# Self messages of an attention edge stage: softmax weights read from a copy in PSUM

## Chip, cores and metric

The kernel runs on one core of one Trainium2 chip. The metric is its time on the device in microseconds, median of three runs.

Engines by their names in the profile: PE is TensorE (matmul; PEld its weight loads), DVE is VectorE, ACT is ScalarE, POOL is GpSimd, SP is SyncE, which only issues transfers. SBUF and PSUM are the core's two on-chip memories with 128 partitions each; PSUM has eight banks of 512 float32 values per partition.

## The reference

A graph network over 12500 nodes and 212500 given edges (sorted by destination, each node's loop among them), then a mixture-of-experts block. What matters here is the attention layer, which is computed twice, with 4 heads of 64 features:

```
h       = (x @ W).reshape(n, 4, 64)
e       = leaky_relu(alpha_s[src] + alpha_d[dst])        # per head
w       = exp(e - emax[dst]);   att = w / segment_sum(w, dst)
out     = segment_sum(att[:, :, None] * h[src], dst)
```

The reference adds one more loop edge to every node. Its message to itself is w(own) * h(own), where w(own) is a number per node and head. The kernel treats these self messages apart from the listed edges.

## The kernel before

**Layout.** All node features stand in SBUF in `K["feat"]`, 128 partitions x 100 windows x 264 values (98 windows hold nodes). Of the 264 values 0 to 255 are the 4 x 64 features, 256 to 259 (`FEAT:ROW`) the source terms, later the own weights, and the last four the destination terms. A copy of the rows with features and source terms lies in HBM as `gat_table`.

**Stages.** Edge tables, input layer, first edge stage (no attention, prefix `gcn_`), batch norm, then for each of two attention layers: input product and table, `build_attention` (ranges, softmax shifts, the nodes' own weights, which L1121 writes to `feat[..., FEAT:ROW]`), `build_edges` (the messages, prefix `gat_`), `build_batch_norm`; then routing, experts and the sum at the end.

**The edge stage.** `build_edges` sets up the buffers and one program per engine. The program for edges whose groups fall into two neighbouring windows (`fast_edges`, the one that runs here) handles NG = 416 groups of 512 edges, each in CH = 4 pieces of 128, in rings of RING = 4 slots. Per group:

- ScalarE copies the group's indices to a slot (L726), and scales two small tables (L734).
- GpSimd issues four indirect transfers (L707) that gather 4 x 128 rows from the table in HBM to a slot of the ring. It waits for the indices, and from the fifth group on until the message made from the slot's former rows is there (`rows_used`, which is `msg_made`).
- SyncE sends a row of destination numbers to all partitions (L716), three groups ahead of its use.
- VectorE builds two one-hot matrices (L801, L802), sums the look-up result (L811), makes the logits (L814 to L816, L814 waits for the gathered rows), the messages (L824: rows times weights, where ScalarE has put the weights in a PSUM bank, `ps_rel` or `ps_as`, L742), and adds finished sums to `feat` (L790, twice).
- TensorE looks up destination terms (L756) and sums messages by destination (L771).

`pace` writes the order on an engine by leads: VectorE does in each turn the message of group t+1, the sum of t-1, the logits of t+2 and the one-hot matrices of t+3; TensorE the sums of t+1 and the look-up of t+3. All engines start the block together, each with a load of the flag that picks the program.

**Around the change.** VectorE alone has work ahead of that program. It copies a table of counts to a PSUM bank (L1007), and in an attention layer multiplies all 98 x 256 features of a partition in place by the own weights, each spread over 64 features, both from `feat` in SBUF (L1012). This gives `feat` the self messages, to which the sums are added later. The semaphore `begun` is used by VectorE only, to order its own instructions. The stage holds seven PSUM banks: `count`, two `ps_sum`, two `ps_near`, `ps_rel` and `ps_as`. L1185 in the batch norm is a product of the same form, by reciprocal weights in a tile `rec` in SBUF, beside GpSimd's additions of L1222.

Of the kernel before, what the change touches and what calls it, by code (L numbers as in the profile page):

```python
# [22 lines left out]
P = 128  # L23
# [4 lines left out]
ALU = mybir.AluOpType  # L28
# [4 lines left out]
HEADS, HID = 4, 64  # L33
FEAT = HEADS * HID
ROW = FEAT + HEADS
# [635 lines left out]
def edge_buffers(T, width, gat):  # L671
    B = dict(count=T.ps("count", (P, P)), idx=T.sb("idx", [P, RING, CH], I32), rows=T.sb("rows", [P, RING, CH, width]),
             hot=T.sb("hot", [P, RING, CH, P]), ps_sum=[T.ps(f"ps_sum{i}") for i in range(2)])
    if gat:
        B.update(mod=T.sb("mod", [P, RING, GE], BF16), hot_t=T.sb("hot_t", [P, RING, GE], BF16),
                 tab=T.sb("tab", [P, RING, 2, 24], BF16), near=T.sb("near", [P, 2, CH, 2 * HEADS]),
                 logit=T.sb("logit", [P, 2, CH, HEADS]), msg=T.sb("msg", [P, 2, CH, ROW]),
                 ps_near=[T.ps(f"ps_near{i}") for i in range(2)])
    return B
# [152 lines left out]
def general_buffers(T, gat):  # L832
    G = dict(rel=T.sb("rel", [P, CH]), win=T.sb("win_now", [P, 1]))
    if gat:
        G.update(relb=T.sb("relb", [P, CH, P]), hot_t=T.sb("hot_tf", [P, GE]), ps_rel=T.ps("ps_rel"),
                 ps_as=T.ps("ps_as"), asb=T.sb("asb", [P, CH, P]), top=T.sb("top", [P, 1]),
                 masked=T.sb("masked", [P, GE]))
    return G
# [133 lines left out]
def build_edges(nc, L, M, K, S, table, mod_rows, width, gat, flag):  # L972

    with ExitStack() as scope:
        T = Mem(nc, scope, L)
        B = edge_buffers(T, width, gat)
        G = general_buffers(T, gat)
        if gat:
            B["weight"] = [G["ps_rel"], G["ps_as"]]
        fast = fast_edges(L, M, K, S, B, table, mod_rows, width, gat)  # L980
        slow = any_edges(L, M, K, S, B, G, table, width, gat)
        begun = M.sem(L + "self_messages")

        def either(eng, one_way, other_way):
            ok = eng.value_load(flag[0:1, 0:1], min_val=0, max_val=1)
            with eng.If(ok != 0):
                one_way(eng)
            if other_way:
                with eng.Else():
                    other_way(eng)  # L990

        with nc.Block() as block:
            @block.gpsimd
            def _(pool):
                either(pool, fast["gather"], slow["gather"])

            @block.scalar
            def _(act):
                either(act, fast["act"], slow["act"] if gat else None)

            @block.tensor
            def _(pe):
                either(pe, fast["pe"], slow["pe"])

            @block.vector
            def _(dve):
                dve.tensor_copy(B["count"][:, :], K["count"][:, :]).then_inc(begun, 1)  # L1007
                dve.wait_ge(begun, 1)
                if gat:

                    body = K["feat"][:, 0:S.NW, 0:FEAT].rearrange("p w (h f) -> p w h f", h=HEADS)
                    dve.tensor_tensor(body, body, K["feat"][:, 0:S.NW, FEAT:ROW].unsqueeze(3).to_broadcast(  # L1012
                        [P, S.NW, HEADS, HID]), ALU.mult).then_inc(begun, 1)
                    dve.wait_ge(begun, 2)
                either(dve, fast["dve"], slow["dve"])

            if gat:
                @block.sync
                def _(sp):
                    either(sp, fast["send_mods"], None)  # L1020
# [383 lines left out]
def build_gnn(nc, M, K, S, x, src, dst, W_gcn, gcn, gats):  # L1404
# [6 lines left out]
    with ExitStack() as scope:  # L1411
        T = Mem(nc, scope)
        K["shift_src"] = T.sb("shift_src", [P, S.NWP, HEADS])
        K["near_tab"] = T.sb("near_tab", [P, S.NWP, 2 * HEADS])
        K["tab24"] = T.sb("tab24", [P, S.NWP, 24], BF16)
        build_edge_tables(nc, T, K, S, src, dst, mod_rows)
        K["dinv"] = T.sb("dinv", [P, S.NW])
        with ExitStack() as part:
            D = Mem(nc, part)
            K["deg"] = D.sb("deg", [P, S.NW])  # L1420
            K["tally"] = D.sb("tally", [P, S.NG])
            build_any_degrees(nc, D, K, S)
            build_gcn_input(nc, D, K, S, x, W_gcn, mod_rows)
            build_fast_degrees(nc, D, K, S)
            build_gcn_table(nc, D, K, S, table0)
        build_edges(nc, "gcn_", T, K, S, table0, mod_rows, HID, False, K["spread_ok"])
        build_batch_norm(nc, "gcn_", T, K, S, HID, *gcn, gat=False)
        Mem.clear_signals(nc)
        for n, (W, a_src, a_dst, bias, gamma, beta) in enumerate(gats):
            L = f"gat{n}_"  # L1430
            table = nc.dram_tensor(L + "table", (S.NW * P, ROW), F32).ap()
            build_gat_input(nc, L, T, K, S, W.shape[0], n > 0, W, a_src, a_dst, table)
            flag = build_attention(nc, L, T, K, S, table)
            build_edges(nc, L, T, K, S, table, mod_rows, ROW, True, flag)
            build_batch_norm(nc, L, T, K, S, FEAT, bias, gamma, beta, gat=True)
            Mem.clear_signals(nc)
# [660 lines left out]
```

## Time and profile before

| | |
|---|---|
| median of 3 runs | 8761.01 us (8760.34 to 8766.04) |
| profiled execution, own time | 8765.76 us |
| its span, first to last instruction | 8763.9 us |
| mean granted TensorE clock | 0.837 of full speed |
| attention edge stages begin (L1012) | 2645.9 and 5113.2 us |
| GpSimd busy | 5700.4 us (65%) |
| gathers of the attention layers (L707) | 3328, 3202.9 us |
| self messages (L1012) | 2 of 26.29 us |
| VectorE waiting for gathered rows at L814 | 1129.7 us |

Row durations are of one execution and are compared with its own time. A row of the timeline names start, duration, engine, line, operation, output and inputs, the number merged, and in brackets the engine's idle time before it and what ended it. A mark "issue" there means that the profile shows nothing that the engine waited for. SPq, PEq and POOLq are the engines' sequencers.

### The profile page before, as it was taken

To read this page: it belongs to the slowest core of one execution; us is meant where nothing else is said; L and a number is where in the kernel's file an instruction comes from. 1 tells how busy PE (TensorE), PEld (TensorE's weight loads), DVE (VectorE), ACT (ScalarE), POOL (GpSimd) and SP (SyncE) were. 2 spreads that over 40 slices of the span, in tenths; PEclk is the share of its full clock that TensorE was granted. 3 is DMA by queue.
4 is the path that set the end of the run, shared out by engine and by line. 5 is a ranking of instruction groups with operands and counts; after the bars stand their busy time and mean duration, and the time that the engine had idled before them with its cause. 6 is when DMAs were issued, how large, how long until landed. Compare 5 with 4: busy or idle time off the path is not lost. (4 is left out here: it accounts for less than half of the span.)

```text
span 8763.9 us, 120133 instructions
## 1 busy us (share of the span) xinstructions
PE 4960.7 (57%) x24975; PEld 3898.8 (44%) x24976; DVE 4991.6 (57%) x11850; ACT 1673.4 (19%) x7117; POOL 5700.4 (65%) x5675
## 2 busy tenths in 40 slices
PE   3433333333354666666665656666666663369994
PEld 2333333333333444444444434444444442349994
DVE  7722222222237777777777777777777777953335
ACT  3400000000031111111111421111111112253331
POOL 0177777777747777777777467777777776605552
PEclk9999999999997777777777877777777786559997
DMA  5411111111124555555553135555555540212226
GB/s 191 147 26 26 26 26 26 26 26 26 26 68 108 133 133 132 133 133 133 132 133 95 35 99 132 132 133 133 133 133 132 133 127 28 76 63 70 70 70 208
DMA packets 488664, 834.96 MB, mean 95 GB/s; under 512 B 119275, under 2 KB 332904, under 8 KB 481958
## 3 DMA queue, kind: packets, MB, share of 16 engines
q0 software_dynamic: 232576, 551.37, 24.7%
q1 hardware_dynamic: 242740, 270.23, 10.4%
q10 hardware_dynamic: 13298, 12.80, 0.4%
q8 instruction: 18, 0.29, 0.0%
q14 instruction: 32, 0.26, 0.0%
HBM read 751.87 MB, written 82.11 MB: 95 GB/s over the span
## 5 line engine op out<-in xcount | busy, mean ns | idle before, releaser
L707 POOL DMA_INDIRECT gat_rows<-gat_table,gat_idx x3328 | 3202.9, 962 | 1040.1 <-issue 902.4
L771 PE MATMUL gat_ps_sum<-gat_msg,gat_hot 128*128 128x260 f32 x6656 | 2395.4, 522 | 1113.4 <-DVE feat L790 1109.1
L771 PEld LDWEIGHTS gat_ps_sum<-gat_msg,gat_hot 128*128 128x128 f32 x6656 | 1641.9, 259 | 1487.5 <-DVE gat_msg L824 1132.6
L707 POOL DMA_INDIRECT gcn_rows<-gcn_table,gcn_idx x1664 | 1570.3, 944 | 857.8 <-issue 506.2
L771 PE MATMUL gcn_ps_sum<-gcn_rows,gcn_hot 128*128 128x64 f32 x3328 | 809.2, 425 | 1294.4 <-issue 946.6
L771 PEld LDWEIGHTS gcn_ps_sum<-gcn_rows,gcn_hot 128*128 128x128 f32 x3328 | 740.6, 327 | 1363.1 <-issue 1363.1
L790 DVE SCALAR_TENSOR_TENSOR feat<-gcn_ps_sum,in_first,feat 128x64 f32 x416 | 118.1, 284 | 1637.5 <-PE gcn_ps_sum L771 1637.5
L814 DVE TENSOR_TENSOR gat_logit<-gat_rows,gat_near 128x16 f32<-128x16 f32 x832 | 148.8, 179 | 1134.9 <-DMA gat_rows<-gat_table,gat_idx 1129.7
L756 PEld LDWEIGHTS gat_ps_near<-gat_tab,gat_hot_t 128*128 128x128 bf16 x6656 | 265.1, 102 | 898.9 <-issue 724.5
L756 PE MATMUL gat_ps_near<-gat_tab,gat_hot_t 128*128 128x24 bf16 x6656 | 312.1, 178 | 538.5 <-DVE gat_hot L802 534.7
L802 DVE TENSOR_TENSOR gat_hot<-gat_count,mod_t 128x512 f32<-128x512 f32 x832 | 566.5, 681 | 0.1
L824 DVE TENSOR_TENSOR gat_msg<-gat_rows,gat_ps_as 128x1024 f32<-128x1024 f32 x416 | 503.0, 1209 | 0.8 <-ACT gat_msg L743 0.8
L824 DVE TENSOR_TENSOR gat_msg<-gat_rows,gat_ps_rel 128x1024 f32<-128x1024 f32 x416 | 503.1, 1209 | 0.0
L726 ACT COPY gcn_idx<-src_t 128x4 int32 (+1 forms) x416 | 80.1, 193 | 1998.8 <-DMA gcn_rows<-gcn_table,gcn_idx 1979.9
L742 ACT ACTIVATE gat_ps_rel<-gat_logit 128x16 f32<-128x16 f32 x416 | 77.9, 187 | 1805.4 <-DVE gat_logit L816 1788.3
L1888 POOL DMA_INDIRECT y_rows<-ffn_y,ffn_row x204 | 202.2, 991 | 321.2 <-DVE ffn_y L1989 306.3
L790 DVE SCALAR_TENSOR_TENSOR feat<-gat_ps_sum,in_first,feat 128x260 f32 x832 | 400.3, 481 | 5.8 <-PE gat_ps_sum L771 5.3
L1918 PE MATMUL ffn_ph<-ffn_xt,ffn_up_now 128*128 128x128 f32 x3264 | 400.2, 276 | 0.0
L790 DVE SCALAR_TENSOR_TENSOR feat<-gat_ps_sum,in_next,feat 128x260 f32 x832 | 398.1, 479 | 0.0
L1933 PE MATMUL ffn_py<-ffn_w,ffn_h 128*128 x1632 | 387.8, 381 | 4.6 <-DMA ffn_b2b<-in_L_ffn_b_dram 4.6
L742 ACT ACTIVATE gat_ps_as<-gat_logit 128x16 f32<-128x16 f32 x416 | 77.9, 187 | 1603.1 <-DVE gat_logit L816 1595.4
L1918 PEld LDWEIGHTS ffn_ph<-ffn_xt,ffn_up_now 128*128 128x128 f32 x3264 | 383.2, 193 | 0.1
(331 smaller groups left out, 7358.4 us busy)
## 6 DMA issues: line engine op xcount, KB each, us to landing
gat_mod<-mod_rows SPq DMA_DIRECT2D x832, 128.0 KB
gi_mods<-mod_rows SPq DMA_DIRECT2D x52, 1024.0 KB, 4.6
gat_rows<-gat_table,gat_idx POOLq DMA_INDIRECT x3328
gcn_rows<-gcn_table,gcn_idx POOLq DMA_INDIRECT x1664, 2.4
gat_table<-feat SPq DMA_DIRECT2D x14, 1820.0 KB, 7.1
mix_rows<-y_rows SPq DMA_DIRECT2D x98, 256.0 KB, 5.1
xn_rows<-ffi_z SPq DMA_DIRECT2D x7, 1792.0 KB, 6.7
out_dram<-feat ACTq DMA_DIRECT2D x48, 256.0 KB
```

What stands on the lines that cost most here:

```text
L707: pool.indirect_dma_start(B["rows"][:, c, k, :], None, table, bass.IndirectOffsetOnAxis(ap=B["idx"][:, c, k:k + 1], axis=0)).then_inc(rows ...
L726: act.copy(B["idx"][:, j, :], at1(K["src_t"], g)).then_inc(idx_staged, 1)
L742: act.activation(weights(B, c % 2), B["logit"][:, c % 2, :, :], ACT.Exp)
L756: mm = pe.matmul(B["ps_near"][b][:, 24 * k:24 * k + 24], B["hot_t"][:, j, k * P:(k + 1) * P], B["tab"][:, j, side, :], start=(side == 0), ...
L771: mm = pe.matmul(B["ps_sum"][b][:, 0:width], B["hot"][:, j, k, :], rhs, start=(k == 0), stop=(k == CH - 1))
L790: ins = dve.scalar_tensor_tensor(out=to, in0=B["ps_sum"][b][:, 0:width], scalar=K[mask][:, one(g)], in1=to, op0=ALU.mult, op1=ALU.add)
L802: dve.tensor_tensor(B["hot"][:, j, :, :], B["count"][:, :].unsqueeze(1).to_broadcast([P, CH, P]), at1(K["mod_t"], g).unsqueeze(2).to_broad ...
L814: link(dve.tensor_tensor(logit, B["rows"][:, j, :, FEAT:ROW], near[:, :, 0:HEADS], ALU.add))
L824: dve.tensor_tensor(out, rows, w, ALU.mult).then_inc(msg_made, 1)
L1888: pool.indirect_dma_start(y_rows, bass.IndirectOffsetOnAxis(ap=row[:, j:j + 1], axis=0), y[:, j, :], None).then_inc(stored[j], 16)
L1918: mm = pe.matmul(ps_h[b][:, k * P:(k + 1) * P], up_now[:, b, d * HD + k * P:d * HD + (k + 1) * P], xt[:, b, d, :], start=(d == 0), stop=(d ...
L1933: mm = pe.matmul(ps_y[b][:, 0:FEAT], h[:, b, k, :], w2[:, bass.ds(e, 1), k, :].squeeze(1), start=(k == 0), stop=(k == HB - 1))
```

## The change

The four own weights of each of 98 windows are copied to a new PSUM tile `ps_own` (392 values per partition, one bank, the eighth), and the product that makes the self messages takes them from there. The copy has an increment of `begun` and VectorE waits for it; the following wait counts to 3 instead of 2. Nothing else is changed: the first edge stage, which has no self weights, is as before.

```diff
         if gat:
             B["weight"] = [G["ps_rel"], G["ps_as"]]
+            own = T.ps("ps_own")[:, 0:S.NW * HEADS].rearrange("p (w h) -> p w h", h=HEADS)
...
                 if gat:
 
+                    dve.tensor_copy(own, K["feat"][:, 0:S.NW, FEAT:ROW]).then_inc(begun, 1)
+                    dve.wait_ge(begun, 2)
                     body = K["feat"][:, 0:S.NW, 0:FEAT].rearrange("p w (h f) -> p w h f", h=HEADS)
-                    dve.tensor_tensor(body, body, K["feat"][:, 0:S.NW, FEAT:ROW].unsqueeze(3).to_broadcast(
-                        [P, S.NW, HEADS, HID]), ALU.mult).then_inc(begun, 1)
-                    dve.wait_ge(begun, 2)
+                    dve.tensor_tensor(body, body, own.unsqueeze(3).to_broadcast([P, S.NW, HEADS, HID]),
+                                      ALU.mult).then_inc(begun, 1)
+                    dve.wait_ge(begun, 3)
                 either(dve, fast["dve"], slow["dve"])
```

## Rows read from the trace of the kernel before

**Rows 1.** Page, part 1: busy us (share of the span) xinstructions of each engine.

```profile
PE 4960.7 (57%) x24975; PEld 3898.8 (44%) x24976; DVE 4991.6 (57%) x11850; ACT 1673.4 (19%) x7117; POOL 5700.4 (65%) x5675
```

**Rows 2.** Page and groups by line: busy us, mean ns | idle before <-releaser.

```profile
L707 POOL DMA_INDIRECT gat_rows<-gat_table,gat_idx x3328 | 3202.9, 962 | 1040.1 <-issue 902.4
...
L824 DVE TENSOR_TENSOR gat_msg<-gat_rows,gat_ps_as 128x1024 f32<-128x1024 f32 x416 | 503.0, 1209 | 0.8 <-ACT gat_msg L743 0.8
...
L801 DVE TENSOR_SCALAR gat_hot_t<-gat_mod,part 128x512 bf16<-128x512 bf16 x832 | 316.1, 380 | 3.8 <-DVE feat L1012 1.5
```

**Rows 3.** Waits of GpSimd over the span: us in total, times, longest us.

```profile
POOL gat_rows L707 <- issue: 902.4, 2963, 0.3
...
POOL gat_rows L707 <- ACT gat_idx L726: 91.8, 214, 13.7
...
POOL gat_rows L707 <- DVE gat_msg L824: 46.0, 151, 0.3
```

**Rows 4.** Timeline, start of attention layer 1: start us, us, engine line operation [idle before].

```profile
2645.56 0.29 DVE L1007 COPY gat_count<-count 128x128 f32<-128x128 f32 x1 [0.30 <-PEq L1096]
2645.89 26.29 DVE L1012 TENSOR_TENSOR feat<-feat 128x25088 f32<-128x25088 f32 x1
2646.16 0.19 ACT L726 COPY gat_idx<-src_t 128x4 int32<-128x4 int32 x1 [5.40 <-PEq L1096]
...
2647.31 25.93 POOL L707 DMA_INDIRECT gat_rows<-gat_table,gat_idx  x1 [13.65 <-ACT gat_idx L726]
...
2673.54 0.95 POOL L707 DMA_INDIRECT gat_rows<-gat_table,gat_idx  x1 [0.30 <-issue]
...
2673.99 0.39 PE L756 MATMUL gat_ps_near<-gat_tab,gat_hot_t 128*128 128x24 bf16 x8 [54.63 <-DVE gat_hot L802]
...
2679.07 0.17 DVE L814 TENSOR_TENSOR gat_logit<-gat_rows,gat_near 128x16 f32<-128x16 f32 x1 [4.41 <-DMA gat_rows<-gat_table,gat_idx]
...
2680.45 1.21 DVE L824 TENSOR_TENSOR gat_msg<-gat_rows,gat_ps_rel 128x1024 f32<-128x1024 f32 x1
...
2681.72 3.84 PE L771 MATMUL gat_ps_sum<-gat_msg,gat_hot 128*128 128x260 f32 x8 [0.74 <-DVE gat_msg L824]
...
2692.32 0.95 POOL L707 DMA_INDIRECT gat_rows<-gat_table,gat_idx  x1 [0.30 <-DVE gat_msg L824]
```

**Rows 5.** Timeline, start of attention layer 2.

```profile
5113.23 26.29 DVE L1012 TENSOR_TENSOR feat<-feat 128x25088 f32<-128x25088 f32 x1
...
5114.58 26.00 POOL L707 DMA_INDIRECT gat_rows<-gat_table,gat_idx  x1 [13.57 <-ACT gat_idx L726]
...
5146.33 0.17 DVE L814 TENSOR_TENSOR gat_logit<-gat_rows,gat_near 128x16 f32<-128x16 f32 x1 [4.32 <-DMA gat_rows<-gat_table,gat_idx]
...
5147.70 1.21 DVE L824 TENSOR_TENSOR gat_msg<-gat_rows,gat_ps_rel 128x1024 f32<-128x1024 f32 x1
...
5159.61 0.94 POOL L707 DMA_INDIRECT gat_rows<-gat_table,gat_idx  x1 [0.30 <-issue]
```

**Rows 6.** Timeline, last groups of attention layer 1.

```profile
4741.86 0.24 DVE L811 TENSOR_REDUCE gat_near<-gat_ps_near 128x32 f32<-128x96 f32 x1
...
4745.69 0.25 DVE L811 TENSOR_REDUCE gat_near<-gat_ps_near 128x32 f32<-128x96 f32 x1
...
4754.60 0.95 POOL L707 DMA_INDIRECT gat_rows<-gat_table,gat_idx  x1 [0.30 <-issue]
```

**Rows 7.** Lines L1185 and L1222: duration ns min/median/max, first and last start us.

```profile
L1185 DVE TENSOR_TENSOR feat<-feat,gat_rec x14: 3884/7643/7661, 4774.7 to 7279.7; - x14
...
L1222 POOL TENSOR_TENSOR gat_pair<-feat x14: 3964/7601/7619, 4778.7 to 7291.4; 128x1792 f32 x8, 128x1792 f32<-128x1792 f32 x6
```

**Rows 8.** Line L707's landing times, and the first gather of the first edge stage.

```profile
DMA to landing us min/median/max: 2.3/2.4/4.4
...
391.46 1.29 POOL L707 DMA_INDIRECT gcn_rows<-gcn_table,gcn_idx  x1 [350.91 <-ACT gcn_idx L726]
```

**Rows 9.** Windows: us, busy us (x) by engine, granted clock, DMA share, GB/s.

```profile
2673.00:2690.00 17.00, 8.07 (x39) 5.88 (x40) 7.07 (x21) 1.75 (x10) 12.74 (x15) 0.50 0.48 125
```

## Prediction, made before the run

> **What bounds the kernel now.** I read the page's engine totals first [rows 1]. No engine is full over the whole span; GpSimd has most (65%). Then the groups by line [rows 2]: the costliest is the row gathers of L707, 3328 in the two attention layers. What ends GpSimd's idle time before them [rows 3] tells whether anything feeds it too slowly: 902.4 us over 2963 times is "issue", 0.30 us each; 46.0 us over 151 times is put down to VectorE's message, never over 0.3 us; 91.8 us over 214 times to ScalarE's index copy, of which 13.65 and 13.57 stand before the first gather of a layer [rows 4, 5], and the other 212 come to 0.30 us each. So once a layer runs, GpSimd waits for nobody: one gather every 1.25 us, 5.0 us for a group of four. The second gather of layer 1 starts at 2673.54 and the last, number 1664, at 4754.60 [rows 4, 6]: 1662 steps of 1.2521 us. Behind the last stands a fixed tail (rows land, last messages and sums, then the batch norm). VectorE in contrast waits at L814 for rows, 4.41 us in the first group [rows 4]. A layer therefore ends when its gathers end, and its time changes by what moves the gathers' start.
>
> The timeline at the layer's start [rows 4] shows what that start costs. VectorE begins the self messages (L1012) at 2645.89 and ends at 2672.18. GpSimd issues its first gather at 2647.31, and that one lasts 25.93 us, until 2673.24; all others take 0.95. It ends 1.06 us after L1012. Layer 2 repeats it: L1012 ends at 5139.52, a gather of 26.00 us ends at 5140.58, again 1.06 later [rows 5]. Of 26 us in which sixteen gathers could be issued (the ring holds four groups) only one is; that is the only place of the stage where GpSimd loses time.
>
> I read this as a block: L1012 takes both inputs from SBUF, and while it runs a gather, which reads its index list in SBUF, does not get through. A second place speaks for such a block. In the batch norm, L1185 is the same product with both inputs in SBUF; its shortest takes 3884 ns, its median 7643, and GpSimd's additions of L1222, which run beside it, go from 3964 to 7601 [rows 7]: the two take turns. What happens with one input in PSUM is seen too: L824, the edges' own messages, has its weights in PSUM. Its 832 instructions, two groups of 416 with the same duration, cover 1006 us of the two layers [rows 2], yet all gathers but the two first average (3202.9 - 25.93 - 26.00) / 3326 = 0.947 us.
>
> **The change part by part.** Removed: the second SBUF input of L1012, twice. Added: one copy of 128x392 values from SBUF to PSUM per layer, one wait of VectorE on its own copy, a PSUM bank. Moved: nothing; all behind the copy starts later by it.
>
> The copy: no row has SBUF to PSUM at this size. The nearest is L1007, which moves 128 values from SBUF to PSUM in 0.29 us [rows 4]. From L1012 and L824 a further element costs (26290 - 1209) / (25088 - 1024) = 1.042 ns [rows 2, 4]; on L1007 that gives 290 + 264 x 1.042 = 565 ns. I take 0.57, bounds 0.29 (as L1007, no price by size) and 0.8 (twice the price by size), plus the 0.04 between L1007's end and L1012's start: 0.6 us. Queued behind it is the multiply and all of VectorE's program; GpSimd, ScalarE and SyncE do not wait for it, as none of them reads that semaphore.
>
> The multiply: L824 with PSUM weights spread over 64 values takes 1209 ns for 1024 elements; extended by 1.042 ns each, 26.29 us for 25088. It stays at 26.3 (bounds: 26.2, and 52.6 if PSUM reads went at half the rate, a rival below). It now ends at 2672.8.
>
> The gathers under it: if the block is gone, the first starts at 2647.3 as before and takes up to 1.3 us (the very first of the first edge stage took 1.29 [rows 8]), then 15 more at 1.25 us: all sixteen are issued by 2667.5, and rows land 2.3 to 4.4 us after issue [rows 8], by 2672, before VectorE wants them. Then GpSimd has to stop: gather 17 needs a free slot, that is the first message. Here the new wait arises. In the trace the first L824 ended at 2681.66, and 4.41 us of what lay before it was the wait for rows at L814 [rows 4]; without that and with 0.6 for the copy it ends at 2681.66 - 4.41 + 0.60 = 2677.85. GpSimd's restart after a real wait is seen at the layer's start: ScalarE's copy ends at 2646.35, the gather starts at 2647.31, so 0.96; no other gather of the attention layers shows a wait over 0.3 us, so this is the price I take [rows 4]. Gather 17 then starts at 2678.8; before, it started at 2692.32 [rows 4]. **Gain 13.5 us.** Layer 2: 5148.91 - 4.32 + 0.60 = 5145.19 for the first message, 5146.15 for gather 17, against 5159.61 [rows 5]: again 13.5.
>
> So the gain is not the 26 us of the blocked gather: ring depth limits what can be issued ahead to 16 gathers (20 us), the first message ends 5.1 us behind the multiply, and restart and copy take 1.6.
>
> Does the head start last? Afterwards VectorE is behind by four groups and has to go faster than GpSimd's 5.0 us. One VectorE turn takes 3.83 us from one L811 to the next with little waiting [rows 6]. TensorE has one group's sum, 3.84 us, and the next look-up, 0.39, both in the first group where its granted clock is 0.50, the lower level of 1.2 GHz [rows 4, 9]: 4.23 us. Both are under 5.0. The gathers of the sixth group need the second message. A message without sums before it ended 2.59 us after its L814 began [rows 4], and the second L814 can begin 0.3 us after the first message: about 2680.8, wanted by 2678.8 + 5.0 - 1.0 = 2682.8. With TensorE as pacemaker the third comes at about 2685.5, wanted by 2687.8. GpSimd thus stops once. The mod rows that SyncE sends into a ring of the same depth leave three turns before L801 wants them; all 832 L801 together sat idle 3.8 us, 1.5 of it behind L1012 [rows 2]. With turns of 4.2 instead of 5.0 us they still have 12 us.
>
> A page speaks partly against this reading. The Trainium skill, "SBUF — State Buffer", section "Who interferes with whom", says that a VectorE instruction with two SBUF inputs collides with GpSimd instructions that read SBUF and not with those that only write; but it also reports that a tensor_tensor did not stall software DMAs in a probe, inferring that their descriptors need only the write side. By the first half of it the sum comes out as forecast (8734), by the probe the long first gather has another cause and the time is that of the first rival (8762). The trace has the gather end 1.06 us behind L1012 twice [rows 4, 5], which is the first half.
>
> **Sum.** Twice 13.5 = 27 us come off the profiled execution's own 8765.76 (span 8763.9): 8738.8, span near 8737. That execution lies 4.8 above the median of three, 8761.01, so I forecast a median of 8734. Ends of the own range: gain per layer 11.5 (copy 0.8, restart longer, some catching-up waits) to 14.5 (restart at 0.3, copy 0.29), so 8732 to 8738, and 3 to 4 us on each side for the runs' spread (8760.34 to 8766.04): 8728 to 8742.
>
> **Rivals.**
> - *The block isn't the second input,* so the change doesn't do what it says. L1012 also writes 25088 values into SBUF in one long instruction, and its successor does so too. If that, or a cold first gather, makes the 25.9 us, the gather stays long and the copy is added: 2 x 0.6, giving 8762. Against it: L824 writes SBUF as well and gathers pass; the first gather of the first edge stage is 1.29 us. For it: the trace has no long instruction with one SBUF input beside a gather, as L824 is over in 1.2 us.
> - *They take turns.* Each of 16 gathers holds VectorE up by its 0.95 us, as L1185 and L1222 do to each other: 15.2 us longer multiply, first message at 2693.1, gather 17 at 2694.0, 1.7 later than now: 8764. Against it: L824 with gathers beside it keeps 1209 ns.
> - *Partial:* catching up costs waits, GpSimd loses 5 to 9 us of the 13.5 per layer while TensorE is at the lower clock: 8744 to 8752. It takes a turn over 5.0 us; the rows add up to 4.2.
> - *Slower:* the multiply with a PSUM input runs at half the rate, by the long 4-value broadcast from a bank. 26.3 us more per layer on VectorE, against a lead of 13.5: +12.8 each, 8787. It decides from 13.5 us more, i.e. from 1.58 ns per element; L824 shows 1.04 for the same form.
>
> **How the numbers follow.** Forecast case 0.83; partial 0.05; block not removed 0.07; turns 0.03; slower 0.02. A measurement can tell 0.2% (17.5 us) from no change. The forecast of -27 clears that with 9 us to spare, a little of that case (0.01) may not. Partial and the two zero cases fall within 0.2%. So faster 0.82, same 0.16, slower 0.02. The likeliest case gives 8734. The restart and the first turns rest on a few rows each, so the range goes below that case's own, to 8724, and above it into the partial case, to 8750.
>
> **What would show it.** Right: the multiply near 26.3 us beside fifteen or more L707 of 0.95 us in the first 20 us; no wait for rows at the first L814; one GpSimd wait of about 11 us, for L824, before gather 17, which starts near 2678.8 and 5146.1; from there 1.25 us steps to a last gather near 4741. Wrong: a first gather still 26 us long; a multiply well over 27 us; several GpSimd waits over 1 us among groups 5 to 10; or a first message much later than 5.1 us behind the multiply.

## The result, and the profile after

Eight runs of each kernel: 8736.35 us (8730.86 to 8739.37) against 8763.65 (8759.73 to 8766.45), 27.3 us less; ratio 0.9969, 95% interval 0.9958 to 0.9980. The forecast was 27 us less, and 8734 for the median. The interval of the ratio reaches 0.0011 to either side, some 10 us, so it is luck that the two differences agree to 0.3 us; the traces below give 26.1. The profiled execution took 8734.13 us, its span is 8732.3.

Of GpSimd the groups by line and its waits (us in total, times, longest) answer to [rows 2, 3]:

```profile
L707 POOL DMA_INDIRECT gat_rows<-gat_table,gat_idx x3328 | 3154.4, 948 | 1062.5 <-issue 903.4
```

```profile
POOL gat_rows L707 <- issue: 903.4, 2966, 0.3
...
POOL gat_rows L707 <- ACT gat_idx L726: 90.3, 209, 13.7
POOL gat_rows L707 <- DVE gat_msg L824: 68.8, 153, 11.5
```

The gathers' busy time is down by 48.5 us, 3202.9 to 3154.4: the two long first ones are gone. The wait for VectorE's message has grown from 46.0 to 68.8 us, and its longest is now 11.5: that is the new stop, once per layer. So 48.5 came off and 22.8 went back on, and the waits of 0.30 us came to 0.5 less; what is left, 26.2, is the gain in the stages.

The start of layer 1 answers to [rows 4]. L1008 copies the counts, L1012 is the new copy, L1015 is the self messages:

```profile
2645.09 0.29 DVE L1008 COPY gat_count<-count 128x128 f32<-128x128 f32 x1 [0.30 <-PEq L1099]
2645.42 0.57 DVE L1012 COPY gat_ps_own<-feat 128x392 f32<-128x392 f32 x1
2645.68 0.19 ACT L726 COPY gat_idx<-src_t 128x4 int32<-128x4 int32 x1 [5.39 <-PEq L1099]
...
2646.02 26.29 DVE L1015 TENSOR_TENSOR feat<-feat,gat_ps_own 128x25088 f32<-128x25088 f32 x1
...
2646.86 1.19 POOL L707 DMA_INDIRECT gat_rows<-gat_table,gat_idx  x1 [13.65 <-ACT gat_idx L726]
...
2665.85 0.95 POOL L707 DMA_INDIRECT gat_rows<-gat_table,gat_idx  x1 [0.30 <-issue]
...
2674.81 0.17 DVE L814 TENSOR_TENSOR gat_logit<-gat_rows,gat_near 128x16 f32<-128x16 f32 x1
...
2676.18 1.21 DVE L824 TENSOR_TENSOR gat_msg<-gat_rows,gat_ps_rel 128x1024 f32<-128x1024 f32 x1
...
2677.45 3.67 PE L771 MATMUL gat_ps_sum<-gat_msg,gat_hot 128*128 128x260 f32 x8 [0.74 <-DVE gat_msg L824]
...
2678.18 0.94 POOL L707 DMA_INDIRECT gat_rows<-gat_table,gat_idx  x1 [11.38 <-DVE gat_msg L824]
...
2683.02 1.21 DVE L824 TENSOR_TENSOR gat_msg<-gat_rows,gat_ps_rel 128x1024 f32<-128x1024 f32 x1
...
2701.03 0.17 DVE L814 TENSOR_TENSOR gat_logit<-gat_rows,gat_near 128x16 f32<-128x16 f32 x1 [1.36 <-DMA gat_rows<-gat_table,gat_idx]
```

VectorE does the same 26.29 us as before, now 0.60 later against L1008. But GpSimd's first gather takes 1.19 us, and fifteen more follow in steps of 1.25; the sixteenth starts at 2665.85, before the multiply has ended. L814 does not wait. Gather 17 is released by the first message, which ends at 2677.39, and starts 0.79 us later. From there on nothing stops it: without the two stops of 11.38 and 11.47, its other 151 waits for a message come to 0.30 us each. The third message, at 2683.02, comes well before its slot is wanted, and at 2701.03 L814 waits for rows again: VectorE has made up its arrears of four groups in 24 us. Layer 2 answers to [rows 5]:

```profile
5098.37 26.29 DVE L1015 TENSOR_TENSOR feat<-feat,gat_ps_own 128x25088 f32<-128x25088 f32 x1
...
5099.12 1.19 POOL L707 DMA_INDIRECT gat_rows<-gat_table,gat_idx  x1 [13.57 <-ACT gat_idx L726]
...
5128.53 1.21 DVE L824 TENSOR_TENSOR gat_msg<-gat_rows,gat_ps_rel 128x1024 f32<-128x1024 f32 x1
...
5130.53 0.94 POOL L707 DMA_INDIRECT gat_rows<-gat_table,gat_idx  x1 [11.47 <-DVE gat_msg L824]
```

The last gathers of the two layers, against 4754.60 [rows 6] and 7221.26 before:

```profile
4741.21 0.94 POOL L707 DMA_INDIRECT gat_rows<-gat_table,gat_idx  x1 [0.30 <-issue]
```

```profile
7192.60 0.94 POOL L707 DMA_INDIRECT gat_rows<-gat_table,gat_idx  x1 [0.30 <-issue]
```

Measured from the copy of the counts (2645.56 before, 2645.09 after), the last gather of layer 1 comes after 2109.0 us before and 2096.1 after, 12.9 less. In layer 2, whose copies start at 5112.90 and 5097.44, it comes after 2108.4 and 2095.2, 13.2 less. These 26.1 us are the effect. The two spans differ by 5.5 us more (0.5 before the first copy, 2.1 between the last gather of layer 1 and the copy of layer 2, 2.9 behind the last gather), in parts of the program that are the same; the medians, 27.3 apart, have 1.2 of it.

### The profile page after: what moved, and what is told of

It is laid out like the page before. It is cut to its first block and busy times, and to the rows that moved or that the text cites. A ratio compares the mean times of both kernels' runs of the same rounds, so it can differ in the third digit from the quotient of the medians.

```text
span 8732.3 us, 120135 instructions
## 1 busy us (share of the span) xinstructions
PE 4947.2 (57%) x24975; PEld 3897.0 (45%) x24976; DVE 4990.5 (57%) x11852; ACT 1672.4 (19%) x7117; POOL 5652.0 (65%) x5675
## 5 line engine op out<-in xcount | busy, mean ns | idle before, releaser
L707 POOL DMA_INDIRECT gat_rows<-gat_table,gat_idx x3328 | 3154.4, 948 | 1062.5 <-issue 903.4
L707 POOL DMA_INDIRECT gcn_rows<-gcn_table,gcn_idx x1664 | 1570.4, 944 | 857.5 <-issue 506.7
L814 DVE TENSOR_TENSOR gat_logit<-gat_rows,gat_near 128x16 f32<-128x16 f32 x832 | 148.0, 178 | 1103.7 <-DMA gat_rows<-gat_table,gat_idx 1096.5
L824 DVE TENSOR_TENSOR gat_msg<-gat_rows,gat_ps_as 128x1024 f32<-128x1024 f32 x416 | 503.0, 1209 | 0.8 <-ACT gat_msg L743 0.8
L824 DVE TENSOR_TENSOR gat_msg<-gat_rows,gat_ps_rel 128x1024 f32<-128x1024 f32 x416 | 503.2, 1210 | 0.0
```

The source lines that it names most:

```text
L707: pool.indirect_dma_start(B["rows"][:, c, k, :], None, table, bass.IndirectOffsetOnAxis(ap=B["idx"][:, c, k:k + 1], axis=0)).then_inc(rows ...
L814: link(dve.tensor_tensor(logit, B["rows"][:, j, :, FEAT:ROW], near[:, :, 0:HEADS], ALU.add))
L824: dve.tensor_tensor(out, rows, w, ALU.mult).then_inc(msg_made, 1)
```

## The experiments

One figure orders them all: the time from the start of gather 1 to that of gather 17 in layer 1. It was 45.01 us in the kernel before [rows 4] and is 31.32 after. The third column is twice the difference from 45.01. The experiments ran on three chips; each ratio is to the kernel before on the chip of that run.

| kernel | gather 1 to 17, us | less than before, two layers | ratio measured (95%) |
|---|---|---|---|
| changed kernel | 31.32 | 27.4 | 0.9969 (0.9958 to 0.9980) |
| weights in an SBUF tile | 45.51 | -1.0 | 1.0003 (0.9994 to 1.0013) |
| inputs swapped | 31.32 | 27.4 | 0.9969 (0.9958 to 0.9980) |
| SBUF, cut in 7 | 38.04 | 13.9 | 0.9985 (0.9976 to 0.9994) |
| SBUF, cut in 49 | 34.67 | 20.7 | 0.9977 (0.9968 to 0.9986) |
| one more instruction ahead | 44.60 | 0.8 | 0.9998 (0.9989 to 1.0007) |
| no self messages | 20.25 | 49.5 | 0.9944 (0.9929 to 0.9960) |
| in the loop, weights in PSUM | 20.31 | 49.4 | 0.9944 (0.9931 to 0.9956) |
| in the loop, weights in SBUF | 21.48 | 47.1 | 0.9952 (0.9940 to 0.9965) |

27.4 us of 8764 are 0.0031, and the ratio is 0.9969. So it goes down the table, within 0.0002, but for the last row (0.9946 by the start, 0.9952 measured), which is explained below.

### Where the weights lie

The first experiment keeps the copy and the product and changes only the memory of the copy.

```diff
-            own = T.ps("ps_own")[:, 0:S.NW * HEADS].rearrange("p (w h) -> p w h", h=HEADS)
+            own = T.sb("own_sb", [P, S.NW * HEADS])[:, :].rearrange("p (w h) -> p w h", h=HEADS)
```

> The own weights are copied to a tile in SBUF instead of PSUM and the self messages read them there; everything else is as in the changed kernel. Theory A (a gather does not get through while a VectorE instruction takes two inputs from SBUF): the first gather of each attention layer lasts about 26 us again, ending 1.06 us behind the multiply, and the time is that of the kernel before plus two copies of about 0.4 us, ratio 1.000. Theory B (it was the re-use of one tile, both inputs out of feat, or the smaller stride of the weights): the gathers run beside the multiply, ratio 0.997, 27 us less than before.

8777.43 us against 8775.77 for the kernel before on that chip, ratio 1.0003. The timeline of layer 1:

```profile
2649.49 0.36 DVE L1012 COPY gat_own_sb<-feat 128x392 f32<-128x392 f32 x1
...
2649.89 26.29 DVE L1015 TENSOR_TENSOR feat<-feat,gat_own_sb 128x25088 f32<-128x25088 f32 x1
...
2650.93 26.31 POOL L707 DMA_INDIRECT gat_rows<-gat_table,gat_idx  x1 [13.66 <-ACT gat_idx L726]
...
2677.54 0.95 POOL L707 DMA_INDIRECT gat_rows<-gat_table,gat_idx  x1 [0.30 <-issue]
```

The multiply ends at 2676.18, the first gather at 2677.24, again 1.06 later. Only the memory of the copy differs from the changed kernel, and with it the whole effect is gone: a tile of its own in SBUF gives nothing. Theory B is out.

Swapping the inputs asks which of them matters.

```diff
-                    dve.tensor_tensor(body, body, own.unsqueeze(3).to_broadcast([P, S.NW, HEADS, HID]),
+                    dve.tensor_tensor(body, own.unsqueeze(3).to_broadcast([P, S.NW, HEADS, HID]), body,
```

> The weights stay in PSUM, but the two inputs of the multiply change places: weights first, features second. Theory A (what counts is how many inputs lie in SBUF): as the changed kernel, first gather 1.2 us, ratio 0.997. Theory C (the second input, wherever it lies, comes over what the gather needs): the first gather lasts 26 us, ratio 1.000.

```profile
2648.68 26.29 DVE L1015 TENSOR_TENSOR feat<-gat_ps_own,feat 128x25088 f32<-128x25088 f32 x1
...
2649.51 1.19 POOL L707 DMA_INDIRECT gat_rows<-gat_table,gat_idx  x1 [13.65 <-ACT gat_idx L726]
...
2680.83 0.94 POOL L707 DMA_INDIRECT gat_rows<-gat_table,gat_idx  x1 [11.36 <-DVE gat_msg L824]
```

8749.66 against 8775.77, ratio 0.9969, first gather 1.19 us: theory C is out. What counts is that one of the inputs, whichever, is not in SBUF.

### How long a gather is held

Weights in SBUF, and the multiply in pieces of 14 windows (`S.WB`) in place of the single one:

```diff
+                    for q in range(0, S.NW, S.WB):
+                        part = body[:, q:q + S.WB]
+                        ins = dve.tensor_tensor(part, part, own[:, q:q + S.WB, :].unsqueeze(3).to_broadcast(
+                            [P, S.WB, HEADS, HID]), ALU.mult)
...
```

> Weights in an SBUF tile as in the run with that copy, and the multiply cut into seven of 14 windows each (3.9 us), no wait between them. Theory A with the block held for one instruction: about one gather gets through at each of the boundaries, so six or seven gathers in the first 27 to 32 us instead of one; nine or ten are still to be issued behind the multiply, so gather 17 comes about 2 to 3 us earlier than in the kernel before, and the whole gains about 5 us, ratio 0.9994. Theory D (GpSimd is held until VectorE has no two-input instruction queued, or is not served between back to back instructions): still one gather under the multiply, ratio 1.000.

```profile
2645.99 26.70 DVE L1017 TENSOR_TENSOR feat<-feat,gat_own_sb 128x3584 f32<-128x3584 f32 x7
...
2647.02 3.92 POOL L707 DMA_INDIRECT gat_rows<-gat_table,gat_idx  x1 [13.66 <-ACT gat_idx L726]
...
2651.24 3.26 POOL L707 DMA_INDIRECT gat_rows<-gat_table,gat_idx  x1 [0.30 <-issue]
...
2670.01 3.50 POOL L707 DMA_INDIRECT gat_rows<-gat_table,gat_idx  x1 [0.30 <-issue]
...
2673.81 0.94 POOL L707 DMA_INDIRECT gat_rows<-gat_table,gat_idx  x1 [0.30 <-issue]
...
2685.06 0.95 POOL L707 DMA_INDIRECT gat_rows<-gat_table,gat_idx  x1 [0.30 <-issue]
```

8761.90 against 8775.77, ratio 0.9985: 13 us, where I had expected 5. The number of gathers was right, seven, one for the end of each piece (the first piece ends at 2649.87, the first gather 1.07 us later). What I had wrong is their price to VectorE: I let the last piece end up to 6 us late. But the seven pieces, 3.88 us each, took 26.70 together, a start every 3.80: none of the gathers held VectorE up. So it is not taking turns; a gather that arrives during a piece gets through when that piece ends, and finishes beside the next one. The six later gathers end 0.82 us behind their piece, the first 1.07, and the difference is that between a stage's first gather (1.19 us) and the others (0.95). The first message ends at 2677.85, so gather 17 has its slot free and does not stop. Theory D is out too.

If that is so, small pieces should need no PSUM at all. The kernel before, its multiply cut in 49:

```diff
+                    for q in range(0, S.NW, 2):
+                        part = body[:, q:q + 2]
+                        ins = dve.tensor_tensor(part, part, K["feat"][:, q:q + 2, FEAT:ROW].unsqueeze(3).to_broadcast(
+                            [P, 2, HEADS, HID]), ALU.mult)
...
```

> The kernel before (no copy, weights read out of feat in SBUF), with the multiply cut into 49 of two windows each, 512 elements, 0.69 us. Theory A, as sharpened by the cut in seven (a gather needs a gap between two-input instructions only at its start and VectorE is not held by it): every gather waits for the end of the piece that runs, on average 0.3 us, so all sixteen get through under the multiply, which takes about 49 x 0.6 = 29 us instead of 26.3; the first message and gather 17 come about 2.5 us later than in the changed kernel: 11 us gained per layer, 22 in all, ratio 0.9975. Rival (each gather that starts takes its turn and holds VectorE, as the batch norm's product and additions do): multiply 29 + 15 us, no gain, ratio 1.000.

```profile
2645.89 30.22 DVE L1014 TENSOR_TENSOR feat<-feat 128x512 f32<-128x512 f32 x49
...
2647.32 1.52 POOL L707 DMA_INDIRECT gat_rows<-gat_table,gat_idx  x1 [13.66 <-ACT gat_idx L726]
...
2649.14 1.27 POOL L707 DMA_INDIRECT gat_rows<-gat_table,gat_idx  x1 [0.30 <-issue]
...
2666.96 0.95 POOL L707 DMA_INDIRECT gat_rows<-gat_table,gat_idx  x1 [0.30 <-issue]
...
2681.99 0.94 POOL L707 DMA_INDIRECT gat_rows<-gat_table,gat_idx  x1 [14.08 <-DVE gat_msg L824]
```

All pieces of both layers (ns min/median/max):

```profile
L1014 DVE TENSOR_TENSOR feat<-feat x98: 676/679/729, 2645.9 to 5132.3; 128x512 f32<-128x512 f32 x98
```

8747.52 against 8768.39, ratio 0.9977. Two gathers take 1.52 and 1.27 us, the others 0.95, and sixteen are out by 2667.9. The multiply takes 30.22 us for the 49 (29 expected), 3.3 more than copy and multiply of the changed kernel, and gather 17 comes 3.35 later than there. Fourteen of the sixteen gathers are not held at all, and the trace shows why: each of them starts within 0.01 us of a piece's start, and their step of 1.25 us is two pieces (0.60 us from start to start, 0.65 where a gather begins). Those pieces take up to 0.73 us instead of 0.68, so here a gather does cost VectorE some 0.05 us, 0.6 us for them all. No run has short pieces of another length, with which more gathers may wait. The cut gives three quarters of the gain for a change of a few lines and no bank.

### Which other instructions hold it

One more instruction of VectorE ahead of the multiply, which has its weights in PSUM as in the changed kernel:

```diff
+                    dve.tensor_scalar(body, body, 1.0, None, ALU.mult).then_inc(begun, 1)
+                    dve.wait_ge(begun, 3)
...
```

> The changed kernel with one more VectorE instruction per layer ahead of the multiply: feat's 98 x 256 values times 1.0 in place, one input, in SBUF. It should run at two elements per cycle, about 13.1 us. Theory E (an instruction with one SBUF input in that faster mode blocks a gather as well): the first gather lasts until 1 us behind it, some 14 us, the other fifteen still fit under the multiply, and the time rises only by VectorE's 13.1 us per layer, 26 in all: ratio about 1.000. Rival (only a second input blocks): first gather 1.2 us, sixteen gathers done in 20 us, the same time, 1.000. The first gather's length tells them apart, not the total.

```profile
2646.98 13.23 DVE L1015 TENSOR_SCALAR feat<-feat 128x25088 f32<-128x25088 f32 x1
...
2647.81 13.46 POOL L707 DMA_INDIRECT gat_rows<-gat_table,gat_idx  x1 [13.65 <-ACT gat_idx L726]
...
2660.24 26.29 DVE L1017 TENSOR_TENSOR feat<-feat,gat_ps_own 128x25088 f32<-128x25088 f32 x1
2661.57 0.95 POOL L707 DMA_INDIRECT gat_rows<-gat_table,gat_idx  x1 [0.30 <-issue]
...
2692.41 0.95 POOL L707 DMA_INDIRECT gat_rows<-gat_table,gat_idx  x1 [12.38 <-DVE gat_msg L824]
```

8767.35 against 8768.39, ratio 0.9998, as both expected; the first gather decides. It takes 13.46 us and ends 1.06 us behind the instruction at 2660.21, which has a single input and runs 25088 values in 13.23 us, 0.53 ns each, twice the rate of the multiply (1.05). So an instruction with a single SBUF input, at twice the multiply's rate, holds a gather as well, as theory E says. Whether it is the rate or the operation that does it no run separates: none scales SBUF values at the single rate. A short instruction of the same kind was there all along: in the trace of the kernel before, the 50 gathers that start with 0.2 to 0.3 us of an L801 still to run (a TENSOR_SCALAR with bf16 values from SBUF, 0.38 us) take 1.05 us on average and at most 1.08, while no gather that starts beside L824, with its weights in PSUM, takes over 0.96. Behind the scaling fifteen gathers pass beside the multiply as ever.

### What is left at the start

The multiply left out altogether, the copy kept; the nodes' own features then go into the sums without their weights:

> The changed kernel with the multiply that makes the self messages left out (so the nodes' own features go into the sums unweighted); the copy to PSUM stays. It gives the least that any place for the multiply can reach. Theory (GpSimd's stop of 11.4 us per layer is all that the multiply still costs): gathers run from the layer's start without a stop, 8713 where the kernel before has 8761, ratio 0.9945, the same as with the multiply moved into the loop. If that one still paid for its 180 small multiplies, this one is faster than it.

```profile
2647.44 1.19 POOL L707 DMA_INDIRECT gat_rows<-gat_table,gat_idx  x1 [13.65 <-ACT gat_idx L726]
...
2667.69 0.94 POOL L707 DMA_INDIRECT gat_rows<-gat_table,gat_idx  x1 [0.30 <-issue]
```

8720.03 against 8768.39, ratio 0.9944: no stop before gather 17, 16 steps in 20.25 us. The limit is 48 us below the kernel before, and the change has reached 27 of them. The rest is the two stops of 11.4 us. The multiply need not stand there: a window's self message has only to be made before the first sum is added to it. In this version eight windows are multiplied ahead of the loop, and window i + 8 in VectorE's turn 4 i:

```diff
...
+                if fn is add and c == 0 and (not isinstance(i, int) or i >= 0):
+                    wait(dve, selfed, i)
+                    f = feat[:, bass.ds(i + FRONT, 1), 0:FEAT].rearrange("p w (h f) -> p w h f", h=HEADS)
+                    o = B["own"][:, bass.ds(i + FRONT, 1), :].unsqueeze(3).to_broadcast([P, 1, HEADS, HID])
+                    dve.tensor_tensor(f, f, o, ALU.mult).then_inc(selfed, 1)
```

> The copy of the weights to PSUM stays, but only the first eight windows are multiplied ahead of the edge loop (2.3 us); the other ninety are multiplied one by one inside VectorE's loop, one in every four groups, eight windows ahead of their sums (0.4 us each). The program for scattered edges, which does not run on these inputs, is not given them. Theory (what is left at the layer's start is GpSimd's stop for the first message, 11.4 us, which ends behind the long multiply): GpSimd no longer stops, gather 17 comes about 11.2 us earlier than in the changed kernel, the time falls by 22 us to about 8714, ratio 0.9943 to the kernel before. Rival (VectorE has no room in the turns, 4.1 of 5.0 us busy): GpSimd waits for messages all along, and the gain is under 10 us or gone.

8725.44 us against 8775.77, ratio 0.9945 (0.9931 to 0.9958). On another chip it was run beside the changed kernel:

> The changed kernel once more, to stand on one chip beside the two that follow. 0.9969 of the kernel before, as it had.

> The kernel with the multiply moved into the loop, weights in PSUM, on the same chip as the changed kernel. The stop of GpSimd before gather 17 was 11.4 us per layer there and is gone here: 0.9945 of the kernel before, so 21 us (0.24%) less than the changed kernel.

8737.19 us for the changed kernel and 8713.94 for this one, kernel before 8765.37: ratios 0.9970 and 0.9944. The new version is 23 us faster than the changed kernel (21 expected) and 51 faster than the one before. Its timeline on that chip, the 180 small multiplies (ns min/median/max) and the gathers' group:

```profile
2646.16 2.29 DVE L1048 TENSOR_TENSOR feat<-feat,gat_ps_own 128x2048 f32<-128x2048 f32 x1
...
2646.99 1.19 POOL L709 DMA_INDIRECT gat_rows<-gat_table,gat_idx  x1 [13.66 <-ACT gat_idx L728]
...
2667.30 0.95 POOL L709 DMA_INDIRECT gat_rows<-gat_table,gat_idx  x1 [0.30 <-issue]
```

```profile
L841 DVE TENSOR_TENSOR feat<-feat,gat_ps_own x180: 401/410/416, 2662.4 to 6885.7; - x176, 128x256 f32<-128x256 f32 x4
```

```profile
L709 POOL DMA_INDIRECT gat_rows<-gat_table,gat_idx x3328 | 3153.8, 948 | 1040.1 <-issue 895.1 <-ACT gat_idx L728 97.8 <-DVE gat_msg L826 47.2
```

Gather 17 follows gather 1 by 20.31 us, as without any self messages: 90 multiplies of 0.41 us per layer, 37 us of VectorE's time, vanish in its waits for rows, which were 1129.4 us in all without self messages and are 1073.0 here. It serves only inputs as here, whose groups move through the windows evenly; the program for scattered edges would need its own self messages.

The last run has the weights of that version in SBUF:

> As the run before, but the weights lie in a tile in SBUF, so that all multiplies take two inputs from SBUF: one of 2.3 us at the start, 90 of 0.4 us in the loop. Theory (a gather waits only for the instruction that runs when it starts): the first gather lasts about 2.9 us instead of 1.2, which costs 1.7 us per layer; in the loop one gather in sixteen can meet a small multiply and lose up to 0.4 us, 90 x 1/3 x 0.2 = 6 us per layer at most, most likely near 1; in all 3 to 15 us over the run before, ratio 0.9950 to 0.9962. Rival (what matters is any two-input instruction, short ones too, since each holds the gather's descriptors back): more than 20 us over it, no better than the changed kernel.

```profile
2648.97 2.31 POOL L709 DMA_INDIRECT gat_rows<-gat_table,gat_idx  x1 [13.67 <-ACT gat_idx L728]
...
2670.45 0.95 POOL L709 DMA_INDIRECT gat_rows<-gat_table,gat_idx  x1 [0.30 <-issue]
...
3730.60 0.41 DVE L841 TENSOR_TENSOR feat<-feat,gat_own_sb  x1
3730.62 1.21 POOL L709 DMA_INDIRECT gat_rows<-gat_table,gat_idx  x1 [0.30 <-issue]
```

```profile
L709 POOL DMA_INDIRECT gat_rows<-gat_table,gat_idx x3328 | 3161.8, 950 | 1040.5 <-issue 893.3 <-ACT gat_idx L728 98.7 <-DVE gat_msg L826 48.4
```

8722.69 us, ratio 0.9952, 8.75 more than with PSUM, inside the 3 to 15 expected. The gathers took 8.0 us more in all (3161.8 against 3153.8): 2.3 in the two first ones, which wait for the end of the 2.29 us piece (2.31 us here, 1.19 with PSUM), and 5.7 over the loops. Of these 3.7 stand in the some fifty gathers that start while a small multiply runs, as at 3730.62: they take up to 1.22 us, and none of the others over 1.08. Short instructions hold gathers too, only briefly.

## Why the prediction was right

- *What bounds a layer.* Gather 17 came 13.7 and 13.6 us earlier, and the last gather 12.9 and 13.2, where the sum took 13.5 to reach the end whole. From gather 17 to the last were 2062.28 and 2061.65 us before, 2063.02 and 2062.07 after. In the two traces that were taken side by side on another chip these stretches are 2063.08 and 2062.88 with the changed kernel and 2062.76 and 2061.41 with the multiply in the loop, so they differ by as much whether GpSimd stopped or not, and it is not shown that the change costs anything here. In eight of the nine rows of the table the start gives the whole time, and behind gather 17 no wait of GpSimd for anything exceeds 0.32 us. The claim that GpSimd's lead is never lost again holds to within 1 us.
- *The block.* Shown by the first two experiments: the memory of one operand, nothing else. That gathers pass beside L824 was the right row to rest on. Why a gather needs SBUF at that moment is not shown; that it is the read of its index list was the prediction's reading, and no run has the list elsewhere.
- *The copy.* 570 ns measured, 565 from the two slopes. The multiply: 26286 ns, 26.29 forecast. No rate is lost to PSUM, so the slower rival is out.
- *The first message.* Forecast 2677.85 on the old clock, that is 32.29 us behind the copy of the counts; measured 2677.39 - 2645.09 = 32.30.
- *The restart.* 0.79 us where 0.96 was taken (from L824's end at 2677.39 to 2678.18; in layer 2 from 5129.74 to 5130.53, the same). Of the terms that place gather 17 this is the only one that was off, by 0.17 us per layer.
- *The stop.* 11.38 and 11.47 us, about 11 forecast.
- *Catching up.* The lower clock held for the first group's sum only (3.67 us); the third message ended at 2684.23, where 2685.5 on the old clock is 2685.0 here, 0.8 us earlier than forecast. No second stop: the partial rival is out.
- *The median.* The forecast started from the median of three runs, 8761.01; that of eight is 8763.65. With the same 27 us it would have been 8736.7. So 8734 was 2.4 us low because of the smaller sample.
- *Taking turns.* Out, and with it one reading of mine. I took the batch norm's pair as evidence for the same block [rows 7]. There two engines alternate and both become slower; here only GpSimd waits, and VectorE keeps 3.80 us per piece. The runs do not say why a GpSimd addition slows VectorE so much and a gather does not.

Of the two statements of the Trainium skill, "SBUF — State Buffer", section "Who interferes with whom", the first is what the runs show for this gather, which has its index list in SBUF. The probe that it reports, in which a tensor_tensor left software DMAs alone, does not carry over to it: 26 us of stall in the run with weights in SBUF. The same section says that an instruction in a two-port mode blocks GpSimd for its whole length, and names tensor_scalar among those that can enter one; the run with one more instruction ahead agrees, 13.46 us for the gather beside a scaling of 13.23.

## What to carry to other kernels

A long VectorE instruction beside GpSimd's gathers is to be judged by its operands: with two inputs in SBUF, or one at double rate, a gather that starts beside it ends only 0.8 to 1.1 us behind it. Put one small operand in PSUM, or cut the instruction, or move it to where its engine waits anyway; the last was worth the most here, as it also removed what the gathers ran into next. And before counting a freed wait at its full length, ask how far the freed engine can run: here ring depth let it keep 27 of 49 us.

## What was not expected of the hardware

- A gather that waits for VectorE costs VectorE next to nothing: seven of them in 26.70 us of back to back multiplies, a piece every 3.80 us, against 26.29 us for the multiply in one. In the run with 49 pieces it is 0.05 us for each gather.
- Whatever the long instruction is, the first gather of a stage, when held, ends 1.06 or 1.07 us behind it (26.29 us multiply twice before and once in the SBUF run, 13.23 us scaling, first 3.88 us piece), a later one 0.82 (the other pieces of 3.88 us). Held by nothing, the first of an attention stage takes 1.19 us, the others 0.95.
